# The low halves of the expert weights made by GpSimd in place of VectorE

## The edit

The function `low` and its calls move from VectorE's program to GpSimd's; it stands at the end of the same steps. What it waits for and signals is the same.

```diff
@@ GpSimd's program
+            def low(h):
+                pool.wait_ge(split_hi, h + 1)
+                G.tensor_tensor(half_of(e_lo, h), raw(h), half_of(e_hi, h).bitcast(F32), ALU.subtract)\
+                    .then_inc(split_lo, 1)
+
...
                     if s == QS - 1 and real(b - 1):
                         keep_weights(b - 1, 1 - slot)
+                    for h in splits_at(b, s):
+                        low(h)
@@ VectorE's program
-            def low(h):
-                dve.wait_ge(split_hi, h + 1)
-                V.tensor_tensor(half_of(e_lo, h), raw(h), half_of(e_hi, h).bitcast(F32), ALU.subtract)\
-                    .then_inc(split_lo, 1)
-
...
-                    for h in splits_at(b, s):
-                        low(h)
```

## The computation

```python
h = _L0_tok_ref(x, ...)                                   # filter bank
h = h + _L0_attn_ref(_layernorm(h, axis=-1), ...)         # Mamba layer, 16 batches x 256 tokens x 512
h = h + _L0_ffn_ref(_layernorm(h, axis=-1), ...)          # attention with expert projections
...
def mix(proj):                                            # q, k, v: 16 experts, 512 x 128 each
    pe = jnp.einsum('nc,ech->neh', x, proj)
    return jnp.einsum('ne,neh->nh', w, pe).reshape(B, T, H)
```

## Where the time went without the edit

| | |
|---|---|
| time, median of 3 runs (lowest to highest) | 3415.99 us (3415.31 to 3423.51) |
| the profiled execution: time, span | 3410.03 us, 3408.3 us |
| busy over the span: TensorE, VectorE, ScalarE, GpSimd | 88%, 84%, 69%, 56% |
| 320 to 380 us: TensorE, VectorE, ScalarE, GpSimd busy | 37.2, 52.2, 53.4, 31.4 us of 60 |
| 380 to 440 us: the same | 36.8, 54.2, 45.7, 46.8 us of 60 |
| 680 to 842 us: the same | 161.4, 150.5, 136.6, 113.7 us of 162 |
| GpSimd's addition of z, 1024 elements per partition, x512 | 2422 ns mean |

### One profiled run, no edit

The page is one execution under the profiler, slowest core; times in us unless marked ns, Lnnn a source line. Parts: engine busy times, 40 slices in busy tenths (PEclk is TensorE's granted clock), DMA queues, the critical chain, the costliest instruction groups (busy, mean ns, idle before and its releaser), DMA issues. The chain is left out here.

```text
span 3408.3 us, 56466 instructions
## 1 busy us (share of the span) xinstructions
PE 3015.8 (88%) x17449; PEld 2653.5 (78%) x17449; DVE 2855.3 (84%) x3294; ACT 2361.2 (69%) x4689; POOL 1916.8 (56%) x1172
## 2 busy tenths in 40 slices
PE   2545666999999999999999999999999988599998
PEld 2544545898889989898988989898988877577776
DVE  8937888999999999999999999999999852277776
ACT  5637888979797888878797888888797720033332
POOL 0013667767767767676767677676668530033333
PEclk9776878999999999999999999999999999899999
DMA  1263632666666566666666666666666577611111
GB/s 40 63 225 120 226 130 62 218 227 237 232 220 252 204 238 228 221 249 220 240 228 236 215 242 222 236 228 227 236 223 254 204 260 279 233 35 64 54 51 57
DMA packets 234495, 650.48 MB, mean 191 GB/s; under 512 B 18784, under 2 KB 110176, under 8 KB 233568
## 3 DMA queue, kind: packets, MB, share of 16 engines
q1 hardware_dynamic: 234208, 646.98, 53.9%
HBM read 590.03 MB, written 56.89 MB: 190 GB/s over the span
## 5 line engine op out<-in xcount | busy, mean ns | idle before, releaser
L851 POOL TENSOR_TENSOR la_y<-la_y,la_z 128x1024 f32<-128x1024 f32 x512 | 1238.8, 2422 | 743.2 <-DVE la_z L1259 735.7
L1249 DVE TENSOR_TENSOR_SCAN la_ps_d<-la_da,la_ps_d 128x1024 f32<-128x1024 f32 x512 | 1170.8, 2287 | 72.2 <-ACT la_da L1002 28.5
L1002 ACT ACTIVATE la_da<-la_dt,la_a 128x255 f32<-128x255 f32 x2048 | 870.3, 503 | 3.8 <-DVE la_ps_d L1249 3.2
L992 ACT ACTIVATE la_dts<-la_dtx_t,la_bc_tok 128x512 f32<-128x512 f32 x1024 | 683.2, 720 | 59.5 <-PE la_ps_d L1482 51.2
L1482 PE MATMUL la_ps_d<-la_ident,la_dts 128*128 128x128 f32 x4096 | 550.4, 279 | 108.6 <-DVE la_z L1259 73.7
L1259 DVE TENSOR_TENSOR la_z<-la_ps_d,la_c_all 128x1024 f32<-128x1024 f32 x512 | 623.7, 1218 | 20.4 <-POOL la_y L851 3.2
L1482 PEld LDWEIGHTS la_ps_d<-la_ident,la_dts 128*128 128x128 f32 x4096 | 483.6, 144 | 175.6 <-issue 97.6
L1506 PE MATMUL la_ps_p<-la_u_t,la_ring 128*128 128x256 f32 x2048 | 497.4, 392 | 25.1 <-DVE la_t L1288 17.9
L1497 PE MATMUL la_ps_q<-la_e_hi,la_x_hi 128*128 128x384 f32 x2048 | 484.7, 358 | 37.1 <-DMA la_e_lo<-wlo_scratch 27.4
L1506 PEld LDWEIGHTS la_ps_p<-la_u_t,la_ring 128*128 128x128 f32 x2048 | 393.3, 198 | 76.0 <-issue 25.1
L1275 DVE SCALAR_TENSOR_TENSOR la_qkv<-la_ps_q,la_wl,la_qkv 128x384 f32<-128x384 f32 x480 | 290.2, 604 | 189.2 <-PE la_ps_q L1497 187.9
(11 more groups left out here) (264 smaller groups left out, 3448.0 us busy)
## 6 DMA issues: line engine op xcount, KB each, us to landing
la_e_hi<-whi_scratch SPq DMA_DIRECT2D x256, 768.0 KB, 4.3
la_e_lo<-wlo_scratch SPq DMA_DIRECT2D x256, 768.0 KB, 5.9
la_ring<-in_w_in SPq DMA_DIRECT2D x128, 512.0 KB, 4.2
la_c_all<-c_scratch SPq DMA_DIRECT2D x128, 256.0 KB, 4.5
la_ring<-in_w_out SPq DMA_DIRECT2D x64, 512.0 KB, 5.5
whi_scratch<-la_e_hi SPq DMA_DIRECT2D x32, 384.0 KB, 2.3
wlo_scratch<-la_e_lo SPq DMA_DIRECT2D x32, 384.0 KB, 3.4
ff_h<-h_scratch SPq DMA_DIRECT2D x17, 512.0 KB, 3.6
```

The lines of the kernel that those rows point to most:

```text
L851: G.tensor_tensor(y[:, ch], y[:, ch], z[:, s % 2], ALU.add).then_inc(y_added, 1)
L992: A.activation(dts[:, t % 2, j], dtx_t[:, j, half * HP:(half + 1) * HP], ACT.Copy, scale=bc_tok[:, slot, j, n:n + 1]).then_inc(dts_ready, 1)
L1002: A.activation(da[:, t % DA_SLOTS, i, 1:T], dt[:, slot, c, 1:T], ACT.Exp, scale=a_w[:, c, n:n + 1])\
L1249: V.tensor_tensor_scan(ps_d[:, s % 2], da[:, s % DA_SLOTS].rearrange("p i t -> p (i t)"), ps_d[:, s % 2], 0.0, ALU.mult, ALU.add).then_inc ...
```

## A guess before measuring

The prediction took VectorE to set batch 0's pace, the next scan standing in order behind the low half. Gains of 15 + 3 + 4 + 1 = 23 us gave 3393 us, range 3378 to 3409 us.

## On the chip

Change in run time: -0.71%.

| | before | after |
|---|---|---|
| time, median (lowest to highest), us | 3415.77 (3415.31 to 3423.51) | 3395.18 (3391.20 to 3398.36) |
| ratio, 95% interval | | 0.9929 (0.9915 to 0.9942) |
| profiled execution: time, span, us | 3410.03, 3408.3 | 3395.21, 3393.4 |

By the medians of four runs each the kernel is 20.6 us faster. The ratio is taken over the runs and is not that of the two medians; it puts the gain at 24 us (20 to 29 us).

What follows compares the result with a forecast made beforehand.

Steps and rivals of the forecast that it cites:

- The collisions: Batch 0: low halves on VectorE cost much by meeting GpSimd additions, 0.95 us alone, 3.02 us met; the move ends this.
- 58 us: Batch 0: VectorE's 24 low halves cost 36.5 us of work plus 21.6 us of waiting; up to this is freed.
- The price on GpSimd: Batch 0: about 1.9 us per low half of 768, some 45 us more, GpSimd's total about 155 us of 192.
- Steps 0 to 17: Batch 0, 109 us: VectorE sheds some 33 us, ScalarE and TensorE give back about half, gain 15 us.
- Steps 18 to 25: Batch 0: GpSimd has 50 us of work against 52.6 us now, so only 3 us come back.
- Steps 26 to 31: End of batch 0: a gain of perhaps 4 us of 30.6 us.
- Nothing behind batch 0 absorbs it: Behind batch 0: the 23 us gain stays whole, as VectorE is over 90% busy to the layer's end.
- The prologue: Before the first scan, where 8 of the 32 low halves are made: a gain of 1 or 2 us, summed as 1.
- The sum: Whole kernel: gains of 15 + 3 + 4 + 1 = 23 us, giving 3393 us.

## Review

### Why the prediction was right, and which term was not

**The main cause.** Before, VectorE set the pace of batch 0: it works in program order, and behind each weighing it had to make a low half before the next scan. The 24 low halves cost it 36.5 us of work and 21.4 us of waiting for ScalarE's high halves (the prediction took 21.6 us, all the idle time ahead of them). Taken away, batch 0 (first scan to the first scan of batch 1) went from 192.1 and 193.0 us in two traces to 168.0 and 165.2 us, and the kernel from 3415.8 to 3395.2 us. In the traces of batch 0 the larger part is the work: with the low halves on GpSimd but VectorE still waiting for each high half, batch 0 took 173.2 us, so 19.4 of 26.0 us are there. The waits add the rest; with the low halves left on VectorE but made one step later, when the high half was there, batch 0 took 181.2 us. The two overlap (11.4 us for the waits taken alone, 6.6 us when they are put back last); part of this is that a low half that starts late runs into GpSimd's addition, 3.8 us of stretching that went with the waits. The times do not show which part is larger: over the kernel before, the kernel with the waits left gained 10 us (3 to 16 us), and the one with the low halves a step later 13 us (8 to 17 us), where the change gained 24 us (20 to 29 us) by the same ratio.

**The collisions.** The prediction said that low halves cost so much because they met GpSimd's work: 0.95 us alone, up to 3.02 us met, and that the scan and the weighing were not stretched. What GpSimd did around the low half that took 3.02 us, from 408.11 to 411.13 us, in the kernel before:

```profile
407.97 2.35 POOL L851 TENSOR_TENSOR la_y<-la_y,la_z 128x1024 f32<-128x1024 f32 x1
...
410.27 3.07 POOL L871 TENSOR_TENSOR la_dt<-la_dt,la_log1p 128x1024 f32<-128x1024 f32 x1
```

That low half started 0.14 us behind the addition and ended 0.8 us after it, nearly the 0.95 us that one takes alone; GpSimd's next operation, started in the meantime, took 3.07 in place of 2.35 us. With GpSimd's additions and corrections in batch 0 cut to almost nothing in the kernel before, the 24 took 23.2 us and batch 0 7.9 us less. After the change scan and weighing keep 2288 and 1225 ns on average, though GpSimd is busy without a gap in steps 18 to 31. The Trainium skill, in "SBUF — State Buffer", section "SBUF: two separate sides", states that VectorE and GpSimd share a port pair that one instruction holds as an exclusive lock to its end while the other blocks; on VectorE's side this goes for operations in a 2-port mode, or with two inputs in SBUF against a GpSimd operation that reads SBUF. By that rule, the trace agrees: the low half with both inputs in SBUF was stretched, scan and weighing with one in PSUM were not.

**Why 58 us freed gave 26 us.** With hardly any low half on either engine (GpSimd's cut from 768 to 16 columns) batch 0 still took 160.4 us: so 32 us is about all that VectorE's 58 us brought. Behind that ScalarE and TensorE hold the steps up: in that kernel VectorE waited 11.2 us for TensorE's transposes (22.4 us less the 11.2 us ahead of the first scan) and 14.4 us for ScalarE, and 1.3 us for GpSimd. With whole low halves on GpSimd batch 0 takes 6.2 us more, the cost of its new work by one trace.

**The price on GpSimd.** For a low half 1.9 us were predicted, and 1.81 to 1.84 us measured. GpSimd's total in batch 0 was to be 155 us and was 137.1 us: its additions fell from 2585 to 2361 ns, as no low half on VectorE met them any more, and some of its work moved behind batch 0. The Trainium skill, in "GPSIMD Engine Reference", section "3.1 Elementwise — side-by-side cycle accounting", has GpSimd 1.96 times as slow as VectorE at an fp32 addition of two tensors of 2048 elements; 1.81 against 0.95 us here is 1.91 times, so the trace agrees.

**The terms, stretch by stretch.** Steps 0 to 17 were to give 15 us and gave 11.7 us in one pair of traces (before and after) and 15.3 us in the other: the size was right. Steps 18 to 25 were to give 3 us, because GpSimd has 50 us of work there against 52.6 us, and gave 10.4 and 9.6 us. This step failed. GpSimd's work was sized well (its instructions of these eight steps run from 383.5 to 431.2 us, 48 us), but it does not bound VectorE within the stretch: VectorE may run two z buffers ahead, and it did, so GpSimd's lag was carried on and paid later. Steps 26 to 31 were to give 4 us and gave 2.1 and 2.9 us; the first ten steps of batch 1, for which nothing was expected, lost 2.7 and 1.0 us. From step 18 to there the sum is 9.7 and 11.5 us where 7 us were forecast. "Nothing behind batch 0 absorbs it" was thus wrong by 2.7 and 1.0 us, though two traces of one kernel differ there by up to 1.7 us. That GpSimd's lag is what was paid is shown by the kernel with its low half cut to 16 columns: steps 18 to 25 took as long (43.2 us), steps 26 to 31 took 4.2 to 5.1 us less, and those ten steps of batch 1 2.2 us less.

**The prologue** was to give 1 us. The first scan lay at 278.6 to 280.7 us in four traces with the low halves on VectorE, at 278.7 to 282.4 us in four with them on GpSimd: no gain is shown, and the first scan came 1.7 us later after the change in both pairs of traces.

**The sum** was 23 us and the measured gain 20.6 us, at 3395.2 us against 3393 us forecast. That it came this close is in part luck: batch 0 alone was to give 22 us and gave 26.0 us, and the surplus was lost again behind it. By the traces, counted from the first scan, 24.1 us are there at step 10 of batch 1. The stretch from there to the last scan of the layer took 2244.8 and 2244.0 us in the two traces before, 2251.2 and 2249.8 us after, and 2250 to 2256 us in the four kernels of the experiments, which do the same work there; whether the change has any part in those 6 us stays open. The two profiled executions of the kernel before were also 6 and 7 us below the median of its own runs, which speaks for chance.

### What to carry to other kernels

An engine that works in order and sets the pace can pay for a side job three times, as VectorE did here: the work, the wait for the job's input, and the stretching where it meets another engine; add up all three before judging a move, and then ask how much the next chain behind lets through (here 32 of 58 us). The receiving engine is not judged by its busy share in a stretch but by the buffers between: with two buffers its lag is carried past the dense steps and paid behind them, so follow it until its queue is empty again. A wait that is long in the trace can be nearly free: 33.4 us of waiting put on VectorE lengthened batch 0 by 5 to 8 us. But a gain read in one stretch is not yet a gain of the kernel: that kernel lost 12 to 14 us by its times.

### What was not expected of the hardware

The first scan of batch 0 came 1.7 us later in the kernel after than in the kernel before, in the first pair of traces and in the second. In the first pair TensorE's granted clock fits all of it. TensorE ran the same 16 projection matmuls at about 227 us in 3.7 us at a granted clock of 1.00 (2.4 GHz) in the kernel before and in 5.4 us in the kernel after, where the clock was 0.72 from 227 to 233 us (partly at 1.2 GHz). But TensorE's timeline of the kernel before, traced again, has the slow form,

```profile
227.27 5.41 PE L1506 MATMUL la_ps_p<-la_u_t,la_ring 128*128 128x256 f32 x16 [2.48 <-DMA la_ring<-in_w_in]
```

and that of the kernel with low halves on GpSimd and the waits on VectorE has the fast one:

```profile
226.98 3.72 PE L1508 MATMUL la_ps_p<-la_u_t,la_ring 128*128 128x256 f32 x16 [3.32 <-DMA la_ring<-in_w_in]
```

TensorE had idled longer ahead of the fast ones (3.32 us) than ahead of the slow ones (2.48 us), so this idle time does not decide it. In the three traces with the fast form the first scan came at 278.6 to 279.3 us, in the five with the slow form at 279.7 to 282.4 us. Both forms occur with the low halves on either engine, so the granted clock in the prologue can move a single trace by the 1.7 us between the two forms, whatever the change does. The 1.7 us of the second pair are something else: both traces have the slow form there, and the 16 matmuls began later, at 228.98 us after the change against 227.27 us before, behind a DMA. Whether the change delays the prologue by a part of this stays open.
